# Values turned by VectorE in 32x32 blocks out of the projection's bank, and another order of the first stage

**Profile.** One profiled execution on the slowest core, in us unless ns is written; L12 is line 12 of the kernel. 1 busy time (PEld: TensorE's weight loads), 2 busy tenths in 40 slices (PEclk: granted clock), 3 DMA queues, 4 the chain that ended last, 5 costly groups with the idle time before them and its releaser, 6 DMA issues.

```text
span 1242.0 us, 21534 instructions
## 1 busy us (share of the span) xinstructions
PE 1212.8 (98%) x7984; PEld 995.0 (80%) x7984; DVE 755.6 (61%) x1330; ACT 483.6 (39%) x767; POOL 468.5 (38%) x277
## 2 busy tenths in 40 slices
PE   4799999999999999999999999999999999999998
PEld 3588888888888888888888888888888888888887
DVE  6577555556655555676766565555655555776664
ACT  4343434344443434455444434343434334431110
POOL 5253433434342435365353424253533334421000
PEclk8799999999999999999999999999999999999999
DMA  7211110101010101012110101010010101010001
GB/s 261 114 46 41 35 51 34 51 33 51 16 51 17 68 17 66 28 59 91 63 52 18 53 16 68 17 68 17 34 51 34 51 34 51 27 35 17 35 34 51
DMA packets 19354, 60.69 MB, mean 49 GB/s; under 512 B 2544, under 2 KB 2672, under 8 KB 19184
## 3 DMA queue, kind: packets, MB, share of 16 engines
q1 hardware_dynamic: 18080, 57.43, 13.1%
q0 software_dynamic: 768, 2.10, 0.5%
q10 hardware_dynamic: 464, 0.60, 0.2%
HBM read 55.92 MB, written 4.19 MB: 48 GB/s over the span
## 4 chain that ended last, share of the span: by engine, by line
PE 95%; DVE 1%; issue 1%; ACT 0%; POOL 0%; ACTq 0%; DVEq 0%
PE proj_ps L1029 16%; PE proj_ps L1031 15%; PE proj_ps L1030 15%; PE y_ps L1029 11%; PE y_ps L1031 11%; PE y_ps L1030 11%; PE soft_ps L1215 6%; PE attn_ps L1277 6%; PE soft_ps L1254 2%; PE soft_ps L1104 1%; PE attn_ps L1042 1%; PE soft_ps L1164 1%; DVE x_lo L736 0%; PE proj_ps L1142 0%; DVE norm L731 0%
## 5 line engine op out<-in xcount | busy, mean ns | idle before, releaser
L418 POOL TENSOR_TENSOR swapped<-swapped,sin_t 128x512 f32<-128x512 f32 x160 | 235.8, 1474 | 613.9 <-ACT swapped L553 611.9
L1029 PE MATMUL proj_ps<-x_hi,wq_hi 128*128 128x512 f32 x512 | 212.3, 415 | 1.2 <-ACT sin_t L534 1.2
L1029 PE MATMUL y_ps<-wo_hi,o_hi 128*128 128x512 f32 x512 | 202.6, 396 | 0.0
L1031 PE MATMUL proj_ps<-x_hi,wq_lo 128*128 128x512 f32 x512 | 202.2, 395 | 0.0
L1030 PE MATMUL proj_ps<-x_lo,wq_hi 128*128 128x512 f32 x512 | 201.1, 393 | 0.0
L1031 PE MATMUL y_ps<-wo_hi,o_lo 128*128 128x512 f32 x512 | 199.6, 390 | 0.0
L1030 PE MATMUL y_ps<-wo_lo,o_hi 128*128 128x512 f32 x512 | 199.5, 390 | 0.0
L783 DVE SCALAR_TENSOR_TENSOR resid<-y_ps,gate_gain,resid 128x512 f32<-128x512 f32 x128 | 95.7, 748 | 148.3 <-PE y_ps L1031 148.3
L641 ACT CAST o_hi<-attn_ps 128x512 fp32r<-128x512 f32 x128 | 68.7, 588 | 282.0 <-PE attn_ps L1277 282.0
L872 DVE TENSOR_TENSOR soft<-soft_ps,mask_bias 128x512 f32<-128x512 f32 x64 | 44.3, 692 | 165.8 <-PE soft_ps L1215 165.7
L771 DVE TENSOR_TENSOR q_rot<-proj_ps,swapped 128x512 f32<-128x512 f32 x128 | 87.9, 687 | 86.5 <-POOL swapped L418 73.3
(11 more groups left out here) (127 smaller groups left out, 1877.6 us busy)
## 6 DMA issues: line engine op xcount, KB each, us to landing
raw<-wq_dram SPq DMA_DIRECT2D x32, 512.0 KB, 3.2
raw<-wo_dram SPq DMA_DIRECT2D x32, 512.0 KB, 3.5
raw<-wkv_dram SPq DMA_DIRECT2D x15, 512.0 KB, 3.2
out_dram<-q_rot SPq DMA_DIRECT2D x16, 256.0 KB, 2.0
raw<-ctx_t_dram SPq DMA_DIRECT2D x6, 512.0 KB, 4.4
resid<-x_dram SPq DMA_DIRECT2D x4, 512.0 KB, 9.1
resid<-x_dram SPq DMA_DIRECT2D x1, 2048.0 KB, 9.4
raw<-a_t_dram SPq DMA_DIRECT2D x2, 512.0 KB, 3.5
```

The lines of the kernel that those rows point to most:

```text
L418: nc.gpsimd.tensor_tensor(swapped[:, u % 2, :], swapped[:, u % 2, :], sin_t[:, g * GROUP:(g + 1) * GROUP], ALU.mult).then_inc(sin_done, 1)
L1029: nc.tensor.matmul(ps, l_hi, r_hi, start=begin and i == 0, stop=False)
L1031: done = nc.tensor.matmul(ps, l_lo, r_hi, start=False, stop=end and i == len(parts) - 1)
```

**Starting point.**

| what | value |
|---|---|
| time, median of 3 (lowest to highest) | 1244.12 us (1243.44 to 1244.47) |
| the profiled execution: own time, span | 1243.87 us, 1242.0 us |
| busy share of the span: PE, DVE, ACT, POOL | 98%, 61%, 39%, 38% |
| chain that ended last: PE | 95% |
| 0 to 45 us: PE busy, DVE busy, granted clock | 24.52 us, 25.97 us, 0.81 |
| 45 to 108 us: PE busy, DVE busy, granted clock | 58.41 us, 43.49 us, 0.95 |
| 254 to 327 us: PE busy, DVE busy, granted clock | 73.00 us, 42.79 us, 1.00 |
| PE waits for `c_lo` (once) | 10.5 us |
| PE waits for `norm` (6 times) | 8.8 us |
| PE waits for `x_lo`, `q_rot`, `sin_t` (once each) | 3.4, 2.0, 1.2 us |

**Reference program.**

```python
# q, k, v per head, rotary embedding on q and k, mask, softmax, values, output projection
q = rope(layernorm(x) @ Wq); k = rope(ctx @ Wk); v = ctx @ Wv
attn = softmax(where(mask == 0, -1e9, q @ k.T / sqrt(128)))
x = x + tanh(g_xattn) * ((attn @ v) @ Wo)
# routed low-rank experts: top 16 of 64, rank 8
z = layernorm(x) @ A_w.T                      # (tokens, 64*8)
x = x + tanh(g_ffn) * ((z * gate) @ B_w.T) * 2
```

**Change tried.** Two things. First, the values no longer pass through ScalarE and TensorE: 16 VectorE transposes read a bank of the projection and write `v_tok`, each with four 32x32 blocks (32 partitions x 128 numbers). They stand in VectorE's order right after the rotation of K of the same group, and TensorE waits for them only ahead of the probabilities times the values.

```diff
-            def keep_values(it, g):
-                dve.wait_ge(v_turned, it * GROUPS + g + 1)
-                nc.vector.tensor_copy(v_tok[:, g * GT:(g + 1) * GT, :].rearrange("p t d -> p (t d)"),
-                                      soft_ps[:, :]).then_inc(v_copied, 1)
+            def keep_values(name, it, opening=False):
+                u, _, g = place(name, opening)
+                dve.wait_ge(proj_done, it * PROJ + (u + 1))
+                if not opening:
+                    dve.wait_ge(attn_done, it * TICKS + (g * PAIRS - 2))
+                by_block = proj_ps[u % BANKS][:, :].rearrange("p (t k j) -> p t k j", t=GT, k=4)
+                for d in range(4):
+                    for k in range(4):
+                        done = nc.vector.transpose(
+                            v_tok[k * BLOCK:(k + 1) * BLOCK, g * GT:(g + 1) * GT, d * BLOCK:(d + 1) * BLOCK],
+                            by_block[d * BLOCK:(d + 1) * BLOCK, :, k, :])
+                done.then_inc(v_copied, 1)
...
# VectorE, iteration
-                    if pair == 0 and not (start and s == 0):
-                        keep_values(it, g)
...
                     if pair == 1 and not last:
                         times_cos(units[2], owner)
                         add_rotated(units[2], owner)
+                        keep_values(units[3], owner)
# ScalarE, iteration
-                    if pair == 1 and not last:
-                        lift_values(units[3], owner)
# TensorE, iteration
-                    if pair == 0 and not (start and s == 0):
-                        turn_values(it, g)
...
-                    if pair == 0:
-                        pe.wait_ge(v_copied, it * GROUPS + g + 1)
...
                     pe.wait_ge(probs_copied, n + 1)
+                    pe.wait_ge(v_copied, it * GROUPS + g + 1)
```

```diff
# loads
+            load_tokens(0)
             load_piece(0, 0)
             load_piece(0, 1)
+            load_first_wq(0)
+            load_mask(0)
+            load_tokens(1)
+            load_first_wq(1)
+            load_mask(1)
+            sp.wait_ge(piece_lo_ready, 1)
             load_piece(0, 2)
+            sp.wait_ge(piece_lo_ready, 2)
             load_piece(0, 3)
...
# TensorE
-            project_context("K0", 0, 0, fresh=True, opening=True)
+            turn_tile(0, 0, None)
+            turn_tile(0, 1, None)
+            project_context("K0", 0, 0, fresh=True, opening=True, aside={0: 2, 1: 3})
             turn_trig(0, 0)
+            project_query("Q0a", 0, 0, fresh=True, opening=True)
+            project_query("Q0b", 0, 0, opening=True)
+            pe.wait_ge(trig_ready, 2)
+            turn_trig(0, 1)
             project_context("V0", 0, 0, opening=True)
-            for t in range(GT):
-                turn_tile(0, t, None)
-            turn_trig(0, 1)
-            pe.wait_ge(trig_ready, 4)
-            project_query("Q0a", 0, 0, fresh=True, opening=True)
-            turn_values(0, 0, opening=True)
-            project_query("Q0b", 0, 0, opening=True)
-            turn_tile(1, 0, None)
-            turn_tile(1, 1, None)
...
# VectorE
+            group_stats(0)
+            moments(0)
+            first_piece_lo(0)
+            normalise(0, 0)
+            normalise(0, 1)
+            first_piece_lo(1)
...
+            dve.wait_ge(wq_lo_ready[0], 1)
+            add_rotated("K0", 0, opening=True)
+            make_bias(0)
+            times_cos("Q0a", 0, opening=True)
+            add_rotated("Q0a", 0, opening=True)
+            dve.wait_ge(wq_hi_ready[1], 1)
+            nc.vector.tensor_tensor(flat3(wq_lo[:, 1]), first_wq[1], flat3(wq_hi[:, 1]).bitcast(F32),
+                                    ALU.subtract).then_inc(wq_lo_ready[1], 1)
+            times_cos("Q0b", 0, opening=True)
+            add_rotated("Q0b", 0, opening=True)
+            normalise(1, 0)
+            normalise(1, 1)
+            dve.wait_ge(wq_lo_ready[1], 1)
+            keep_values("V0", 0, opening=True)
+            make_bias(1)
...
# ScalarE, first tick
+                    if first and half == 0 and s == 0:
+                        turned_hi(1, 0)
+                        turned_hi(1, 1)
                     if not last:
                         swap(units[1], owner)
+                    if first and half == 0 and s == 0:
+                        piece_part(0, 2)
+                        piece_part(0, 3)
```

More of the change, by code:

```diff
@@ L27 @@
 GB = GROUP // S
+BLOCK = 32
 PAIRS = H // KVH // 2
@@ L41 @@
 SEQ = ["Q0a", "Q0b", "K0", "V0", "Q1a", "Q1b", "Q2a", "Q2b", "K1", "V1", "Q3a", "Q3b"]
-OPENING = ["K0", "V0", "Q0a", "Q0b"] + SEQ[4:]
+OPENING = ["K0", "Q0a", "Q0b", "V0"] + SEQ[4:]
 PROJ = len(SEQ)
@@ L182, in flamingo_block @@
         rope_done = sem("rope_done")
-        v_lifted = sem("v_lifted")
-        v_turned = sem("v_turned")
         v_copied = sem("v_copied")
@@ L221, in flamingo_block @@
         straight_v = straight[:, :, :].rearrange("p s n -> p (s n)")
-        piece_raw = [[raw[:, 1, :], raw[:, 2, :], k_rot_v, v_tok_v]] + [
+        piece_raw = [[raw[:, 1, :], raw[:, 2, :], raw[:, 1, :], raw[:, 2, :]]] + [
             [raw[:, 2, :], raw[:, 2, :], raw[:, 0, :], raw[:, 1, :]]] * 2
-        mask_raw = [o.bitcast(I32) for o in (q_rot[:, 0, :], q_rot[:, 1, :], soft_v, prob_t_v)]
+        mask_raw = [o.bitcast(I32) for o in (soft_v, prob_t_v, raw[:, 0, 0:GROUP], raw[:, 0, GROUP:2 * GROUP])]
+        first_wq = [k_rot_v, v_tok_v]
         trig_place = [[straight_v, raw[:, 0, :]], [raw[:, 2, :], raw[:, 2, :]]]
-        trig_ps = [[(y_ps[0], y_ps[1]), (soft_ps, proj_ps[2])], [(attn_ps[0], attn_ps[1])] * 2]
+        trig_ps = [[(y_ps[0], y_ps[1])] * 2, [(attn_ps[0], attn_ps[1])] * 2]
         attn_v = [a[:, :].rearrange("p (t h q) -> p t h q", t=GT, h=2) for a in attn_ps]
@@ L271, in tokens_of, with tile_bank @@
             return resid[:, (j % FFN_GROUPS) * GT + t, :]
+        def tile_bank(j, t):
+            return (y_ps if j == 1 and t >= 2 else attn_ps)[t % 2]
         def x_cols(j, t):
@@ L345, in _, with load_mask, load_tokens, load_first_wq @@
             sp.dma_start(pos_i[:, :], pos).then_inc(pos_landed, 16)
+            def load_mask(part):
+                for r in range(2):
+                    sp.dma_start(mask_raw[part][r * S:(r + 1) * S, :], mask[:, part * GROUP:(part + 1) * GROUP]
+                                 ).then_inc(mask_landed[part], 16)
+            def load_tokens(group):
+                for i in range(2 * group, 2 * group + 2):
+                    sp.dma_start(resid[:, 2 * i:2 * i + 2, :], x[:, 2 * i:2 * i + 2, :]).then_inc(x_landed[group], 16)
+            def load_first_wq(pair):
+                sp.dma_start(first_wq[pair], wq[pair * P:(pair + 1) * P, :]).then_inc(wq_landed[pair], 16)
+            load_tokens(0)
             load_piece(0, 0)
             load_piece(0, 1)
-            for i in range(2):
-                sp.dma_start(resid[:, 2 * i:2 * i + 2, :], x[:, 2 * i:2 * i + 2, :]).then_inc(x_landed[0], 16)
+            load_first_wq(0)
[4 more added lines that the diff above has]
+            sp.wait_ge(piece_lo_ready, 1)
             load_piece(0, 2)
+            sp.wait_ge(piece_lo_ready, 2)
             load_piece(0, 3)
[L352 to L361, removed]
             sp.wait_ge(trig_turned, GROUPS)
+            for part in range(GROUPS, HALVES * GROUPS):
+                load_mask(part)
+            sp.wait_ge(bias_ready, HALVES * GROUPS)
             load_wo(0, 0)
-            sp.wait_ge(wq_lo_ready[0], 1)
+            sp.wait_ge(piece_lo_ready, 3)
             load_wo(1, 0)
             sp.dma_start(resid[:, TILES:2 * TILES, :], x[:, TILES:2 * TILES, :]).then_inc(x_rest_landed, 16)
+            sp.wait_ge(piece_lo_ready, PIECES)
             for half in range(HALVES):
@@ L419, in times_sin, with iteration @@
                                         sin_t[:, g * GROUP:(g + 1) * GROUP], ALU.mult).then_inc(sin_done, 1)
-            def iteration(it, h=None, moments_of=None):
+            def iteration(it, h=None, moments_of=None, start=False):
                 ending = h == HALVES
@@ L442, in iteration @@
                         times_sin(name, owner)
+                    if start and s == 0:
+                        piece_part(0, 2)
+                        piece_part(0, 3)
                     if s == 1:
@@ L467, in _ @@
             gather(0, 0)
+            wkv_part(1)
+            inverse_root(0)
             pool.wait_ge(wkv_lo_ready, 1)
@@ L471, in _ @@
             times_sin("K0", 0, opening=True)
-            inverse_root(0)
-            wq_part(0, 1)
+            inverse_root(1)
             times_sin("Q0a", 0, opening=True)
-            inverse_root(1)
-            wq_part(1, 1)
             times_sin("Q0b", 0, opening=True)
@@ L481, in _ @@
                     pool.wait_ge(trig_ready, 6)
-                iteration(half * KVH, moments_of=half + 1)
+                iteration(half * KVH, moments_of=half + 1, start=half == 0)
                 with pool.Fori(1, LAST) as g:
@@ L522, in turned_hi @@
```

(78 more changed lines are left out.)

13 lines of the change are left out of this document (removed).

**Predicted.** Behind the first stage TensorE was taken to set the time, busy without waits. 1244.1 us less 14.3 for the values' turning and 4.5 for the first stage gave 1225.3; predicted 1225 us, range 1218 to 1232.

**After the run.** Run time went down by 0.87%.

The changed kernel takes 1233.68 us (median of 4 runs, 1233.16 to 1234.98) against 1244.03 us before: ratio 0.9913, 95% interval 0.9896 to 0.9931. It is 10.4 us faster, not the 19 us that were forecast, and 1.7 us above the upper end of the range. The profiled execution took 1234.98 us, its span 1233.2 us.

What follows compares the result with a forecast made beforehand.

Steps and rivals of the forecast that it cites:

- What the turning is worth to TensorE: Ticks that turn values on TensorE: turning costs 0.46 us and goes away in 31 ticks, 14.3 us less.
- The price of the transposes: VectorE, each group of values: one transpose takes between 0.20 and 0.32 us, sixteen take 3.2 to 5 us.
- I expect no new wait: TensorE in the iterations: transposes fall where VectorE idles 4.61 us ahead of the masked scores, so no wait is added.
- The slack of 3.8 us: Softmax chain: even 1 us over, probabilities are ready at 318.4 and TensorE turns them only at 322.18.
- VectorE's busy time: VectorE over the whole kernel: busy some 75 us more.
- The first stage: Work ahead of and around the first scores: scores start near 40 us instead of 46.22, 4.5 us less in all.
- the values' term: Iterations: taking the values' turning off TensorE in 31 ticks saves 14.3 us.
- the part that is given back: First tick: sixteen transposes and a bias before the first softmax, plus extra ScalarE casts, offset some gain; no separate size.
- The sum: Whole kernel: 1244.1 - 14.3 - 4.5 = 1225.3 us.

**Why the prediction was wrong.**

**The cause of the outcome.** Nearly the whole gain is the first stage's: what TensorE saved by the values' new way, it lost again to waits that this way brought. With the new first stage and the values turned the old way the kernel took 1234.44 us; with the old first stage and the values turned by VectorE it took 1243.32 us, which cannot be told from the 1243.97 us of the kernel before, measured beside both. The forecast had it the other way round: 14.3 us from the values, 4.5 us from the first stage.

**What the turning is worth to TensorE** was forecast as 0.46 us in 31 ticks. (A tick is a quarter of an iteration; there are 64, numbered from 0, and the values were turned in the even ones.) The size was right: undisturbed even ticks went from 16.98 to 16.51 us. But only 24 ticks kept it in full, 11.3 us; five got longer instead, and ticks 30 and 62 kept 0.2 us each.

**The price of the transposes** was forecast as 0.20 to 0.32 us each, 3.2 to 5 us for sixteen. They take 0.312 us, one starts every 0.325 us, and sixteen take 5.20 us: just over the upper end. In an ordinary tick that does no harm, as forecast: the softmax starts 0.5 us later than before, and TensorE does not wait.

**"I expect no new wait"** is the step that failed. It was read from one ordinary tick. TensorE does wait anew, five times for `o_lo` (8.4 us) and four times for `resid` (1.4 us). In the first and the last iteration of a half, VectorE has further work in the same gap: 3.4 us of token statistics ahead of ticks 2, 4, 34 and 36, two normalisations ahead of tick 32. The kernel before hid it in the 4.6 us of idle time that the transposes now fill. 5.2 and 3.4 us do not fit, and the softmax starts 3.8 us late. TensorE then waits 1.6 us for `o_lo` (the low part of the attention output, which the output projection reads) and 0.4 us for `resid`; its matmuls behind the two waits start 1.8 and 0.6 us later than they would, and such a tick takes 19.0 us instead of 16.5. The five late ticks take 11.4 us more than in the kernel before. With those statistics cut to 8 of 512 columns and the transposes whole, four of the five fell to 16.9 us and the kernel to 1224.81 us.

**The slack of 3.8 us** was read at the wrong consumer. The prediction compared the end of the probabilities with TensorE's turning of them. But `o_lo` is made in the middle of the softmax chain and is wanted earlier: in a late tick TensorE comes to it 6.8 us after the scores' start, and in the kernel before it is ready 4.5 us after (1.2 us to the masked scores, 3.3 us more). The slack there is about 2.3 us. With 3.8 us of lateness, 1.5 us are left uncovered, and 1.64 us of wait was measured.

**The fifth late tick** has a reason that no sum of lengths shows. Ahead of tick 32 the transposes push two normalisations under a pair of GpSimd subtractions of 4.73 us; they end only once those have ended. The two took 1.25 us before the change, when they were done before GpSimd began to subtract, 3.21 us after it, and 5.89 us with half of the transposes left out, when they began just ahead of GpSimd's pair. With the two normalisations ahead of the transposes tick 32 fell from 21.95 to 18.32 us, but the same order in the iteration's other odd tick put the normalisations there under a subtraction as well, ticks 30 and 62 rose by 2.2 and 3.8 us, and the kernel took 1236.27 us. VectorE's normalisations and GpSimd's subtractions ahead of tick 32, before the change:

```profile
580.47 1.25 DVE L731 TENSOR_SCALAR norm<-resid,mean,rstd 128x512 f32<-128x512 f32 x2
583.47 4.75 POOL L382 TENSOR_TENSOR c_lo<-raw,c_hi 128x1024 fp32r<-128x1024 f32 x2
```

After:

```profile
573.17 4.73 POOL L400 TENSOR_TENSOR c_lo<-raw,c_hi 128x1024 fp32r<-128x1024 f32 x2
575.44 3.21 DVE L742 TENSOR_SCALAR norm<-resid,mean,rstd 128x512 f32<-128x512 f32 x2
```

Of the 3.2 us that tick 32 lost against the kernel before, the delay accounts for about half: with the same wait of 1.8 us and the clock at 1.00 behind it the tick took 20.4 us, and the other 1.5 us are the granted clock, which fell to 0.71 in the 4 us behind the wait.

**VectorE's busy time** was forecast to rise by some 75 us and rose by 163. The forecast's own price gives more than it said: 31 times 3.2 to 5 us, less 22 us for the copies that go away, is 77 to 133 us. The transposes took 159.7 us and the copies had taken 21.8, 138 us more. Nearly all the rest is one multiplication, the last of the softmax: 76.2 us in 64 ticks where it took 46.5, because the softmax, which starts later in the even ticks, now has it beside GpSimd's work in 31 of them, at 1.7 us instead of 0.7. In an ordinary tick that costs TensorE nothing.

**The first stage** was forecast at 4.5 us less, as the least certain term; alone it measured 9.5 us. That is the term of the sum that was too small, and it made up for a third of the 13.9 us by which the values' term was too large; that the total came within 8.4 us of the forecast is luck to that extent. The first scores start at 33.2 us, where 40 us were estimated. The forecast started from 25 us of TensorE's waits ahead of the scores; about 22 us lie there, and the wait of 3.4 us for `x_lo` lies behind them. TensorE starts later (15.16 us, it was 10.52), but from there it works almost without a wait, and from about 20 us on at its full level of 2.4 GHz (granted clock 1.00, a large matmul every 0.23 us), where before it stood idle and ran near the level of 1.2 GHz. Which part of the new order brings this wasn't tried: the order, the split of the low parts and the work put off were only changed together. Before, in stretches of 5 us (TensorE's busy time first, the granted clock behind the engines):

```profile
20.00:25.00 5.00, 1.97 (x8) 1.57 (x8) 4.91 (x8) 1.93 (x4) 1.83 (x1) 0.60 1.04 287
25.00:30.00 5.00, 3.88 (x16) 3.14 (x16) 5.00 (x10) 2.82 (x6) 2.58 (x1) 0.50 0.04 10
30.00:35.00 5.00, 4.42 (x11) 3.51 (x12) 2.15 (x12) 0.53 (x2) 0.00 (x0) 0.53 0.92 334
```

After:

```profile
20.00:25.00 5.00, 5.00 (x29) 4.17 (x28) 4.16 (x10) 2.26 (x5) 1.06 (x1) 1.00 0.97 307
25.00:30.00 5.00, 5.00 (x28) 4.24 (x27) 3.48 (x11) 3.99 (x7) 3.58 (x3) 1.00 0.01 3
30.00:35.00 5.00, 4.13 (x46) 3.20 (x45) 4.31 (x10) 1.02 (x2) 2.37 (x1) 1.00 0.37 110
...
40.00:45.00 5.00, 0.92 (x5) 0.42 (x3) 4.17 (x7) 3.06 (x6) 1.18 (x1) 0.94 0.00 0
45.00:50.00 5.00, 3.32 (x16) 2.92 (x18) 4.93 (x9) 4.41 (x7) 4.24 (x4) 0.50 0.00 0
50.00:55.00 5.00, 5.00 (x53) 4.38 (x51) 3.96 (x6) 1.07 (x2) 1.98 (x1) 0.54 0.28 89
```

The stretches from 40 us on are the part that is given back, as forecast in kind. 13.0 us ahead at the first scores, the kernel is 8.4 us ahead at the start of tick 2. In tick 0 the softmax starts at 39.7 us, behind 5.20 us of transposes and a bias, though the scores were done at about 34.4. Behind the softmax in VectorE's order stand the normalisations of two more tiles, and for these TensorE runs dry, to come back at the lower level:

```profile
45.63 1.97 PE L1071 MATMUL y_ps<-eye,norm 128*128 128x128 f32 x8 [4.71 <-DVE norm L742]
```

With half of the transposes left out this wait is 2.0 us instead of 4.7, and tick 0 is 2.64 us shorter, the whole length that was taken away. The casts on ScalarE seem to have cost little: TensorE's only wait on ScalarE in these two ticks is 1.05 us, for the copy of the turned probabilities.

**The sum.** Forecast: 1244.1 - 14.3 - 4.5. Measured: the first stage gave about 9.5 us, the iterations 0.4 us, 1244.0 - 9.5 - 0.4 = 1234.1 us; 1233.68 us was timed. The 9.5 us are a difference of medians, with an interval of 7 to 11 us; in the single traces the lead at the start of tick 2 is 8.4 us in the changed kernel and 10.0 us with the first stage alone, and 1.0 us of that difference lies ahead of the first scores, where TensorE came to its full pace about 2 us later in the one than in the other.

**What to carry to other kernels.**

Work that is moved into an engine's idle time has to fit in every repetition, not in the typical one: look at the first and the last iteration, where one-off work often uses the same gap. Measure the slack at every consumer behind the delayed chain, the earliest first, not at the end of the chain. And where VectorE and GpSimd both work on SBUF, check what each new order puts side by side, in all places to which the edit applies: here the same swap took 3.6 us off tick 32 and put 6.1 us on ticks 30 and 62.

**What the runs showed of the hardware.**

- A VectorE transpose of four 32x32 blocks of 4-byte numbers, from PSUM to SBUF, took 0.312 us (0.292 to 0.324 in 512 of them), and sixteen in a row 5.20 us, one every 0.325 us, so these do not overlap (each writes another group of 32 partitions than the one before it). Other VectorE instructions do: a tensor operation of 0.69 us is followed 0.61 us after its start by one that need not wait for it (301.40 and 302.01 us in the changed kernel).
- Their length did not change beside GpSimd's work: 5.20 us beside two of GpSimd's subtractions ahead of tick 30. The normalisations, SBUF to SBUF, did: 1.00 us alone, 3.21, 3.36 and 5.89 us where they met subtractions of 2.4 us each, ending 0.3 to 0.8 us after GpSimd. The softmax's last multiplication, both inputs in SBUF, takes 0.69 us undisturbed and 1.7 us in 31 of the 32 even ticks of the changed kernel, beside GpSimd's multiplication by `sin_t`. Which of the two pays depends here on which begins: in tick 16 of the kernel before, VectorE's began 0.08 us ahead and took 0.69 us, and GpSimd's took 1.76 us; in tick 16 of the changed kernel, VectorE's began 0.12 us behind and took 1.72 us, and GpSimd's took 1.29 us. The Trainium skill, SBUF — State Buffer, section "SBUF: two separate sides", calls the port pair that the two engines share an exclusive lock and not a split of bandwidth: whichever instruction starts first has it for its whole length, and the other is blocked. This trace agrees that the blocked one ends only behind the other (1.00 us became 5.89 us, 0.8 us behind GpSimd's end), and the two multiplications agree on who is blocked. The first of the two normalisations with half of the transposes does not: by the recorded starts it began 0.40 us ahead of GpSimd's pair, and yet it took 5.43 us, through both subtractions, while GpSimd's pair kept its 4.73 us.
- After a wait of 1.8 us in tick 32 the granted clock was 0.71 over the next 4 us in the changed kernel and 0.57 with the values alone changed, but 1.00 with small statistics and with half of the transposes, after the same wait. That is the difference between 21.95 and 20.4 us for this tick. With the normalisations put first both cases stand in one execution: behind waits of 2.23 us the clock stayed at 1.00 in tick 30 and read 0.59 in tick 62. What decides it stays open.
